# A new issue order on all four engines of a cross-attention and FP4 feed-forward kernel

## The chip, the core and the metric

One core of a Trainium2 chip runs the whole kernel. The metric is device microseconds (us) of one execution; lower is better. TensorE (PE), VectorE (DVE), ScalarE (ACT) and GpSimd (POOL) each run their own instruction list in order and meet only at semaphores.

## The reference

For each of 32 samples (128 rows of 128 numbers, with a context of 128 rows of 256):

```python
def reference(x, ctx, seq_len, b, w_gate, w_up, w_down):
    K, V = split(ctx)                                   # 128 and 128 columns
    logits = heads(layernorm(x)) * 8**-0.5 @ heads(K).T + b   # 16 heads of 8 columns
    logits = logits - 1e12 * (key >= seq_len)
    x = x + softmax(logits) @ heads(V)
    y = layernorm(x)
    h = silu(fp4(y) @ fp4(w_gate).T) * (fp4(y) @ fp4(w_up).T)    # 352 columns
    return x + fp4(h) @ fp4(w_down).T
# fp4: per block of 16, scale = max|.|/6, values rounded to 0, .5, 1, 1.5, 2, 3, 4, 6
```

## The kernel before

All inputs are loaded to SBUF at the start, in three chunks. After that every engine runs `run_steps`: its own `step(t)` for t = -4 to 37, in which each operation is written for the sample `n = t + offset`. The kernel is a software pipeline written by hand: the order of the blocks inside a `step` and their offsets are the order of issue, and nothing reorders them. One step advances each of some ten samples by one stage.

The path of one sample, with the short names used below:

- **First norm**: DVE `bn_stats` and `bn_aggr` on x (stats1, aggr1); POOL `ln_var`, `ln_pow` (the power -0.5), `ln_slope`, `ln_shift`; ACT writes the normed q. One POOL group of four serves the first norm of one sample and the second norm of an older one.
- **Scores**: q, k and a masked q are split and turned by PE through one PSUM bank, `rows_ps`, which ACT empties. PE computes the scores of half of the heads into `s_ps`, DVE takes the row maxima (max0 for the first half, max1 for the second); the maxima go into the masked q by a DVE CAST and a subtraction. PE then computes the scores again, transposed and shifted, into `st_ps`; ACT takes the exponential of each half (exp0, exp1); PE weighs V (`weigh`).
- **Residual and second norm**: ACT copies the output, PE turns it, DVE takes a reciprocal and `o_norm`, POOL adds it to x (`x_all`), DVE does stats2 and aggr2, POOL the `ln_` group again, ACT writes the normed x into `g_in`.
- **FP4 and feed-forward**: DVE amax, scale, inv; POOL `g_scaled`; ACT `g_abs`; DVE `g_shifted` and `g_grid`; POOL `gq`; PE turns it, ACT copies `gq_t`; PE gate and up; ACT tanh; DVE `gated`, then h into `g_in`. The h of a sample is quantized in the same 480 columns as the x of the sample two later (`H_LAG` = 2), so amax of sample n+2 follows h of sample n. PE down closes the path and DVE adds its result to x; SP writes two samples per DMA.

Around the loop stand a start, in which the weights are quantized by the same operations in pieces between the first steps (w_step, 1152 columns), and an end, in which the last samples run out and PE issues filler matmuls (`keep_warm`).

Of the kernel before, what the change touches and what calls it, by code (L numbers as in the profile page):

```python
# [5 lines left out]
F32 = mybir.dt.float32  # L6
# [17 lines left out]
def cross_attention_fp4_ffn(nc, x, ctx, seq_len, key_bias, w_gate, w_up, w_down, out):  # L24
    B, S, U = x.shape
    DH = 8
# [31 lines left out]
    with ExitStack() as stack:  # L58
# [151 lines left out]
        FIRST_STEP, LAST_STEP = -4, B + 5  # L210
# [67 lines left out]
        def _(pool):  # L278
# [34 lines left out]
            def step(t):  # L313
                n = t - 3
                if in_grid(n):

                    wait(pool, grid_vec[G_GRID], n + 1)
                    wait(pool, gq_turned, n)
                    nc.gpsimd.tensor_tensor(blocks(gq[:, 0:G]), blocks(g_grid[:, :]), each_block(g_scale[:, :]), ALU.mult).then_inc(gq_pool, 1)  # L319
                n = t + 3  # L320
                if here(n):

                    wait(pool, q_act, n + 1)
                    wait(pool, qm_turned, n - 2)
                    copy(q_split[:, n % 3, :, 0:2, :], times(heads(q_f[:, n % 2, :]), 2)).then_inc(q_prep[Q_H], 1)
                    wait(pool, q_prep[Q_H], n + 1)
                    nc.gpsimd.tensor_tensor(q_split[:, n % 3, :, 2, :], heads(q_f[:, n % 2, :]), q_split[:, n % 3, :, 0, :].bitcast(F32),  # L327
                                            ALU.subtract).then_inc(q_prep[Q_L], 1)
                n = t - 2
                if in_grid(n):  # L330

                    wait(pool, grid_vec[G_INV], n + 1)
                    wait(pool, grid_vec[G_SHIFTED], n)
                    nc.gpsimd.tensor_tensor(blocks(g_scaled[:, :]), blocks(g_in[:, :]), each_block(g_inv[:, :]), ALU.mult).then_inc(grid_vec[G_SCALED], 1)  # L334
                n = t + 2
                if here(n):

# [3 lines left out]
                n = t  # L341
# [9 lines left out]
                if t == 1:  # L351

                    pool.wait_ge(w_vec[G_GRID], 1)
                    nc.gpsimd.tensor_tensor(blocks(w_raw[:, :]), blocks(w_grid[:, :]), each_block(w_scale[:, :]),
                                            ALU.mult).then_inc(w_pool, 1)
                n = t - 1
                if here(n):

                    wait(pool, res_vec[O_NORM], n + 1)
                    nc.gpsimd.tensor_tensor(x_all[:, n, :], o_norm[:, :], x_all[:, n, :], ALU.add).then_inc(res_vec[O_RES], 1)  # L360
                n = t + 4
                if in_norms(n):
# [5 lines left out]
                    nc.gpsimd.tensor_tensor(ln_var[:, :], ln_mv[:, :, 1], eps[:, :].broadcast_to((P, 2)), ALU.add).then_inc(ln_pool[POW_EPS], 1)  # L368

                    wait(pool, ln_pool[POW_EPS], n + 1)  # L370
                    wait(pool, slope_pool, n)
                    nc.gpsimd.tensor_tensor(ln_pow[:, :], ln_var[:, :], half_neg[:, :].broadcast_to((P, 2)), ALU.pow).then_inc(ln_pool[POW_ROOT], 1)  # L372

# [4 lines left out]
                    if n == 0:  # L378
                        pool.wait_ge(signs_vec, 4)
                    nc.gpsimd.tensor_tensor(ln_slope[:, :, :], ln_pow[:, :].unsqueeze(1).broadcast_to((P, 2, 2)), ln_signs[:, n],  # L380
                                            ALU.mult).then_inc(slope_pool, 1)

# [6 lines left out]
        def _(act):  # L389
# [7 lines left out]
            def step(t):  # L397
                n = t - 1
# [5 lines left out]
                n = t  # L404
# [5 lines left out]
                n = t - 2  # L410
# [9 lines left out]
                n = t + 3  # L420
                if here(n):

                    wait(act, shift_pool, n + 1)
                    wait(act, q_prep[Q_L], n - 1)
                    nc.scalar.activation(q_f[:, n % 2, :], x_all[:, n, :], ACT.Identity, bias=ln_shift[:, LN1:LN1 + 1],
                                         scale=ln_slope[:, 0, LN1:LN1 + 1]).then_inc(q_act, 1)
                n = t - 1
                if here(n):

                    wait(act, pv_done, n + 1)  # L430
                    wait(act, o_turned, n)
                    copy(o_cols[:, :], o_ps[:, 0, :]).then_inc(o_kept, 1)
                n = t
                if here(n):

# [442 lines left out]
```

## Time and profile before

| | us |
|---|---|
| three runs | 286.28, 290.3, 292.41 |
| median of the runs | 290.3 |
| the profiled execution | 288.42 |
| its span in the trace | 286.6 |
| PE, DVE, ACT, POOL busy | 249.5, 241.6, 218.0, 193.4 |
| TensorE clock granted, mean | 0.994 |

The span has three parts: about 50 us until all stages are filled, then some 195 us of equal steps, then about 40 us in which the pipeline empties. An engine's rows are in the order of issue; a row's start less the start of the row ahead of it is what the instruction ahead cost the engine, and that can be less than its duration, since neighbours overlap.

### The profile page before, as it was taken

The numbers are of one execution on the slowest core, as the hardware profiler recorded it, in microseconds if no ns is written. First come the engines' busy times: TensorE is split into PE (matmuls) and PEld (weight loads), VectorE is DVE, ScalarE is ACT, GpSimd is POOL, SyncE is SP. The second block draws the span as 40 slices with busy tenths as digits, with TensorE's granted clock in tenths as the row PEclk, the third lists the DMA queues.
The fourth block names the chain that finished last, engine by engine and source line by source line (L and its number), as shares of the span: only waits on it lengthen the run. The fifth ranks groups of instructions, "written<-read, shape, count | busy, mean of one in ns | idle before, by whom it ended". The sixth has DMA issues, their size and how long they took to land. (4 is left out here: it accounts for less than half of the span.)

```text
span 286.6 us, 9314 instructions
## 1 busy us (share of the span) xinstructions
PE 249.5 (87%) x3291; PEld 194.5 (68%) x3291; DVE 241.6 (84%) x608; ACT 218.0 (76%) x426; POOL 193.4 (67%) x400
## 2 busy tenths in 40 slices
PE   0699786889999999999999999999999999876985
PEld 0598674667777776777777777777777777655775
DVE  5454577999999999999999999999999999867551
ACT  2415678999999998999999999999999998773230
POOL 5613556777777777777777777777777776665331
PEclk9999999999999999999999999999999999999799
DMA  4996000000000000000000000000000000000000
GB/s 123 317 327 192 2 3 1 2 2 0 3 22 3 18 2 22 2 19 2 22 3 18 2 23 2 21 1 22 3 21 0 21 3 22 0 22 0 22 18 21
DMA packets 11582, 9.55 MB, mean 33 GB/s; under 512 B 720, under 2 KB 10768, under 8 KB 11536
## 3 DMA queue, kind: packets, MB, share of 16 engines
q1 hardware_dynamic: 11536, 8.95, 10.5%
q8 instruction: 27, 0.44, 0.7%
q14 instruction: 19, 0.16, 0.2%
HBM read 6.85 MB, written 2.10 MB: 31 GB/s over the span
## 5 line engine op out<-in xcount | busy, mean ns | idle before, releaser
L709 PEld LDWEIGHTS s_ps<-k_rows,q_rows 26*128 26x128 f32 x512 | 34.5, 190 | 24.0 <-ACT k_rows L391 15.6
L699 PE MATMUL rows_ps<-ident_f,q_split 128*128 128x128 f32 x256 | 41.0, 284 | 8.6 <-POOL q_split L327 8.6
L368 POOL TENSOR_TENSOR ln_var<-ln_mv,eps 128x2 f32<-128x2 f32 x37 | 17.3, 468 | 43.4 <-DVE ln_mv L677 36.0
L709 PE MATMUL s_ps<-k_rows,q_rows 26*128 26x128 f32 x512 | 43.5, 288 | 3.1 <-DVE neg_max L580 1.5
L580 DVE TENSOR_REDUCE neg_max<-s_ps 128x8 f32<-128x1024 f32 x32 | 39.0, 1219 | 7.7 <-PE s_ps L709 7.7
L403 ACT ACTIVATE probs<-st_ps 128x1024 f32<-128x1024 f32 x32 | 32.7, 1023 | 13.8 <-PE st_ps L713 13.8
L713 PE MATMUL st_ps<-qm_rows,k_rows 28*128 28x128 f32 x512 | 42.4, 283 | 0.0
L334 POOL TENSOR_TENSOR g_scaled<-g_in,g_inv 128x480 f32<-128x480 f32 x34 | 34.1, 1004 | 11.3 <-DVE g_inv L545 9.4
L613 DVE TENSOR_REDUCE neg_max<-s_ps 128x8 f32<-128x1024 f32 x32 | 37.3, 1167 | 4.2 <-PE s_ps L709 4.2
L438 ACT ACTIVATE probs<-st_ps 128x1024 f32<-128x1024 f32 x32 | 32.8, 1026 | 9.0 <-PE st_ps L713 9.0
L832 PE MATMUL gate_ps<-w_gate_t,gq_t 128*128 128x352 f32 x64 | 27.7, 514 | 13.6 <-ACT gq_t L391 13.6
L319 POOL TENSOR_TENSOR gq<-g_grid,g_scale 128x480 f32<-128x480 bf16 x34 | 34.1, 1004 | 6.3 <-DVE g_grid L553 6.3
L725 PE MATMUL o_ps<-probs,v_pad 128*32 128x128 f32 x1024 | 34.6, 276 | 2.6 <-ACT probs L403 2.5
L699 PEld LDWEIGHTS rows_ps<-ident_f,q_split 128*128 128x128 f32 x256 | 28.9, 143 | 10.7 <-issue 8.6
L713 PEld LDWEIGHTS st_ps<-qm_rows,k_rows 28*128 28x128 f32 x512 | 33.5, 185 | 1.2 <-issue 1.2
L725 PEld LDWEIGHTS o_ps<-probs,v_pad 128*32 128x32 f32 x1024 | 26.0, 109 | 7.0 <-ACT probs L403 3.9
L391 ACT ACTIVATE gq_t<-gate_ps 128x512 f32<-128x512 f32 x34 | 20.2, 593 | 12.3 <-PE gate_ps L815 12.3
L372 POOL TENSOR_TENSOR ln_pow<-ln_var,half_neg 128x2 f32<-128x2 f32 x37 | 26.0, 702 | 2.9
L538 DVE TENSOR_REDUCE g_inv<-g_in 128x30 f32<-128x480 f32 x34 | 22.2, 653 | 6.3 <-ACT g_in L418 3.3
L767 PE MATMUL up_ps<-w_down_t,gq_t 128*128 128x128 f32 x192 | 27.5, 280 | 0.0
L845 PE MATMUL up_ps<-w_up_t,gq_t 128*128 128x352 f32 x64 | 26.6, 498 | 0.3
L551 DVE SCALAR_TENSOR_TENSOR g_shifted<-g_abs,g_scaled 128x480 f32<-128x480 bf16 x34 | 21.9, 644 | 5.6 <-ACT g_abs L463 5.6
(94 smaller groups left out, 593.7 us busy)
## 6 DMA issues: line engine op xcount, KB each, us to landing
kv_all<-in_ctx_dram SPq DMA_DIRECT2D x1, 3072.0 KB, 21.0
out_dram<-x_all SPq DMA_DIRECT2D x16, 128.0 KB, 1.8
kv_all<-in_ctx_dram SPq DMA_DIRECT2D x1, 768.0 KB, 7.2
x_all<-in_x_dram SPq DMA_DIRECT2D x1, 384.0 KB, 5.3
kv_all<-in_ctx_dram SPq DMA_DIRECT2D x1, 256.0 KB, 3.6
w_raw<-in_L_ffn_w_down_dram SPq DMA_DIRECT2D x1, 176.0 KB, 4.1
x_all<-in_x_dram SPq DMA_DIRECT2D x1, 128.0 KB, 2.2
w_raw<-in_L_ffn_w_gate_dram SPq DMA_DIRECT2D x1, 128.0 KB, 3.3
```

The source lines that it names most:

```text
L319: nc.gpsimd.tensor_tensor(blocks(gq[:, 0:G]), blocks(g_grid[:, :]), each_block(g_scale[:, :]), ALU.mult).then_inc(gq_pool, 1)
L334: nc.gpsimd.tensor_tensor(blocks(g_scaled[:, :]), blocks(g_in[:, :]), each_block(g_inv[:, :]), ALU.mult).then_inc(grid_vec[G_SCALED], 1)
L403: nc.scalar.activation(probs[:, n % 2, 1], st_ps[:, :, :, :].rearrange("p e i q -> p (e i) q"), ACT.Exp).then_inc(exp_done[1], 1)
L438: nc.scalar.activation(probs[:, n % 2, 0], st_ps[:, :, :, :].rearrange("p e i q -> p (e i) q"), ACT.Exp).then_inc(exp_done[0], 1)
L580: nc.vector.tensor_reduce(neg_max[:, 0:HC], scores, AX_X, ALU.max, negate=True).then_inc(max_vec[MAX0], 1)
L613: nc.vector.tensor_reduce(neg_max[:, HC:H], scores, AX_X, ALU.max, negate=True).then_inc(max_vec[MAX1], 1)
L699: last = nc.tensor.transpose(rows_ps[:, i, :], src[:, 4 * i:4 * i + 4].rearrange("p h s d -> p (h s d)").bitcast(F32), ident_f[:, :])
L709: last_s = nc.tensor.matmul(s_ps[:, e, i, :], q_rows[at, n % 2, i, :], k_rows[at, n % 3, i, :], start=True, stop=True)
L713: last_t = nc.tensor.matmul(st_ps[:, e, i, :], k_rows[at, m % 3, i, :], qm_rows[at, i, :], start=True, stop=True)
L725: last = nc.tensor.matmul(o_ps[32 * i:32 * i + 32, 0, c * P:(c + 1) * P], v_pad[:, p, i, 64 * e + 32 * c:64 * e + 32 * c + 32], probs[:, p ...
L767: last = nc.tensor.matmul(down_ps, gq_t[:, 1 + c, :], w_down_t[:, c, :], start=(c == 0), stop=(c == IC - 1))
L832: nc.tensor.matmul(gate_ps[:, 0:I], gq_t[:, 0, :], w_gate_t[:, 0:I], start=True, stop=True).then_inc(gate_done, 1)
```

## The change

Each engine's blocks are put into another order, with other offsets where an operation moves across the border of a step (`FIRST_STEP`, `LAST_STEP` grow to -6 and 39). No operation of the samples is added, removed or resized. PE's fillers at the end are called in each step from t = 33 on; with two steps more and four or five calls of 8 a step they grow from 160 to 224. On ACT `g_abs` and tanh move ahead of exp1. On PE up moves one step later, behind the first half of scores, down comes first, the turn of k and gate last. On DVE max0 of the sample after next comes late in the step, the second norm's pieces stand between max1, CAST and the subtraction, and h comes behind `gated` with `g_grid` between. On POOL `g_scaled` and `x_all` follow each other, ahead of the q split and the `ln_` group, and the weights' last product comes one step later.

```diff
-        FIRST_STEP, LAST_STEP = -4, B + 5
+        FIRST_STEP, LAST_STEP = -6, B + 7
...
 # GpSimd, end of the step
+                n = t - 2
+                    nc.gpsimd.tensor_tensor(blocks(g_scaled[:, :]), blocks(g_in[:, :]), each_block(g_inv[:, :]), ALU.mult).then_inc(grid_vec[G_SCALED], 1)
                 n = t - 1
                     nc.gpsimd.tensor_tensor(x_all[:, n, :], o_norm[:, :], x_all[:, n, :], ALU.add).then_inc(res_vec[O_RES], 1)
+                n = t + 3
+                    copy(q_split[:, n % 3, :, 0:2, :], times(heads(q_f[:, n % 2, :]), 2)).then_inc(q_prep[Q_H], 1)
...
 # ScalarE, head of the step
+                n = t - 2
+                    nc.scalar.activation(g_abs[:, :], g_scaled[:, :], ACT.Abs, scale=ROUND_FACTOR).then_inc(grid_abs, 1)
+                n = t - 3
+                    nc.scalar.activation(th[:, :], gate_ps[:, 0:I], ACT.Tanh, scale=0.5).then_inc(tanh_done, 1)
+                n = t
                     nc.scalar.activation(probs[:, n % 2, 1], st_ps[:, :, :, :].rearrange("p e i q -> p (e i) q"), ACT.Exp).then_inc(exp_done[1], 1)
...
 # VectorE
-                n = t - 4
+                n = t - 3
                     nc.vector.scalar_tensor_tensor(g_in[:, U:G], gated[:, :], 0.5, up_ps[:, 0:I], ALU.mult, ALU.mult).then_inc(ffn_vec[F_H], 1)
+                n = t + 2
+                    nc.vector.tensor_reduce(neg_max[:, 0:HC], scores, AX_X, ALU.max, negate=True).then_inc(max_vec[MAX0], 1)
+                n = t - 1
+                if n == -4:
                     w_step(G_AMAX, G_SCALE, G_INV)
+                if n == -3:
+                    w_step(G_SCALED)
+                if n == -1:
+                    w_step(G_SHIFTED, G_GRID)
...
 # TensorE: up, one step later, behind the first half of the scores
+                n = t - 4
+                    wait(pe, ffn_vec[F_H], n)
+                    wait(pe, out_vec, n - H_LAG)
+                    wait(pe, gq_kept, n + 1)
+                    nc.tensor.matmul(up_ps[:, 0:I], gq_t[:, 0, :], w_up_t[:, 0:I], start=True, stop=True).then_inc(up_done, 1)
```

VectorE in a full step before, from stats1 to scale (`neg_max` at L580 is max0; `g_in` is h, `g_inv` at L538 is amax, `ln1_stats` and `ln2_stats` belong to the two norms):

```order
L646 BN_STATS ln1_stats<-x_all 128x6
L652 TENSOR_TENSOR x_all<-up_ps,x_all 128x128
L660 BN_AGGR ln_mv<-ln1_stats 128x2
L668 BN_STATS ln2_stats<-x_all 128x6
L551 SCALAR_TENSOR_TENSOR g_shifted<-g_abs,g_scaled 128x480
L677 BN_AGGR ln_mv<-ln2_stats 128x2
L553 SCALAR_TENSOR_TENSOR g_grid<-g_abs,g_shifted 128x480
L688 SCALAR_TENSOR_TENSOR gated<-th,gate_ps 128x352
L580 TENSOR_REDUCE neg_max<-s_ps 128x8
L588 SCALAR_TENSOR_TENSOR g_in<-gated,up_ps 128x352
L538 TENSOR_REDUCE g_inv<-g_in 128x30
L543 TENSOR_SCALAR g_scale<-g_inv 128x30
```

VectorE in a full step of the change, from stats2 to inv (`neg_max` at L646 is max0):

```order
L604 BN_STATS ln2_stats<-x_all 128x6
L609 CAST q_split<-neg_max 128x2x2x4
L615 BN_AGGR ln_mv<-ln2_stats 128x2
L620 TENSOR_TENSOR q_split<-neg_max,q_split 128x2x2x4
L561 SCALAR_TENSOR_TENSOR g_shifted<-g_abs,g_scaled 128x480
L629 SCALAR_TENSOR_TENSOR gated<-th,gate_ps 128x352
L563 SCALAR_TENSOR_TENSOR g_grid<-g_abs,g_shifted 128x480
L640 SCALAR_TENSOR_TENSOR g_in<-gated,up_ps 128x352
L646 TENSOR_REDUCE neg_max<-s_ps 128x8
L548 TENSOR_REDUCE g_inv<-g_in 128x30
L670 BN_AGGR ln_mv<-ln1_stats 128x2
L553 TENSOR_SCALAR g_scale<-g_inv 128x30
L555 RECIPROCAL g_inv<-g_scale 128x30
```

aggr2 now ends ahead of `g_shifted`, not between it and `g_grid`; a max stands between h and amax, aggr1 between amax and scale, `gated` between `g_shifted` and `g_grid`.

GpSimd in a full step of the change, from the `ln_` group to the next one (before, the q split stood between `gq` and `g_scaled`, and `k_split` and `v_pad` between `g_scaled` and `x_all`):

```order
L371 TENSOR_TENSOR ln_var<-ln_mv,eps 128x2
L377 TENSOR_TENSOR ln_pow<-ln_var,half_neg 128x2
L387 TENSOR_TENSOR ln_slope<-ln_pow,ln_signs 128x4
L393 TENSOR_TENSOR ln_shift<-ln_slope,ln_mv 128x2
L324 TENSOR_TENSOR gq<-g_grid,g_scale 128x480
L329 TENSOR_TENSOR k_split<-kv_all,k_split 128x16x8
L303 TENSOR_SCALAR v_pad<-kv_all 128x8x2x8
L346 TENSOR_TENSOR g_scaled<-g_in,g_inv 128x480
L351 TENSOR_TENSOR x_all<-o_norm,x_all 128x128
L303 TENSOR_SCALAR q_split<-q_f 128x16x16
L362 TENSOR_TENSOR q_split<-q_f,q_split 128x16x8
```

The q split now runs directly ahead of the `ln_` group.

TensorE, the last five rows before (`gate_ps<-ident_f,gq` turns the last h, `w_down_t` is the last down, `ident_b` are fillers):

```order
L815 MATMUL gate_ps<-ident_f,gq 128x128 x4
L738 MATMUL s_ps<-ident_b 128x128 x16
L767 MATMUL up_ps<-w_down_t,gq_t 128x128 x3
L738 MATMUL s_ps<-ident_b 128x128 x32
L58 UNCONDITIONAL_BRANCH
```

and in the change:

```order
L833 MATMUL gate_ps<-ident_f,gq 128x128 x4
L749 MATMUL s_ps<-ident_b 128x128 x8
L759 MATMUL up_ps<-w_down_t,gq_t 128x128 x3
L749 MATMUL s_ps<-ident_b 128x128 x96
L58 UNCONDITIONAL_BRANCH
```

Behind the last down stand 96 fillers in place of 32, ahead of it 8 in place of 16.

## Rows read from the trace of the kernel before

**Rows 1.** Busy time by stretch: start:end, length, then busy us (instructions) of each engine
```profile
140.00:180.00 40.00, 38.00 (x537) 29.05 (x536) 39.07 (x99) 36.50 (x74) 30.59 (x61) 1.00 0.05 12
```

**Rows 2.** Waits from 100 to 240 us: total us, times, longest
```profile
PEld gate_ps L832 <- ACT gq_t L391: 12.7, 20, 0.6
```

**Rows 3.** Timeline of VectorE in one step: start us, us, engine, line, operation
```profile
150.21 0.51 DVE L588 SCALAR_TENSOR_TENSOR g_in<-gated,up_ps 128x352 f32<-128x352 f32 x1
150.81 0.65 DVE L538 TENSOR_REDUCE g_inv<-g_in 128x30 f32<-128x480 f32 x1
151.50 0.18 DVE L543 TENSOR_SCALAR g_scale<-g_inv 128x30 f32<-128x30 f32 x1
151.72 0.34 DVE L545 RECIPROCAL g_inv<-g_scale 128x30 f32<-128x30 f32 x1
...
153.21 0.38 DVE L624 CAST q_split<-neg_max 128x16 fp32r<-128x16 f32 x1
...
154.19 0.17 DVE L660 BATCH_NORM_AGGREGATE ln_mv<-ln_stats 128x2 f32<-128x6 f32 x1
154.35 0.29 DVE L668 BATCH_NORM_STATS2 ln_stats<-x_all 128x6 f32<-128x128 f32 x1
154.56 0.64 DVE L551 SCALAR_TENSOR_TENSOR g_shifted<-g_abs,g_scaled 128x480 f32<-128x480 bf16 x1
155.12 0.17 DVE L677 BATCH_NORM_AGGREGATE ln_mv<-ln_stats 128x2 f32<-128x6 f32 x1
155.24 0.66 DVE L553 SCALAR_TENSOR_TENSOR g_grid<-g_abs,g_shifted 128x480 bf16<-128x480 bf16 x1
```

**Rows 4.** Timeline of GpSimd in the same step
```profile
152.14 1.00 POOL L334 TENSOR_TENSOR g_scaled<-g_in,g_inv 128x480 f32<-128x480 f32 x1
153.10 0.45 POOL L339 TENSOR_TENSOR k_split<-kv_all,k_split 128x128 fp32r<-128x128 f32 x1
...
153.87 0.46 POOL L360 TENSOR_TENSOR x_all<-o_norm,x_all 128x128 f32<-128x128 f32 x1
155.44 0.51 POOL L368 TENSOR_TENSOR ln_var<-ln_mv,eps 128x2 f32<-128x2 f32 x1 [1.12 <-DVE ln_mv L677]
156.03 0.70 POOL L372 TENSOR_TENSOR ln_pow<-ln_var,half_neg 128x2 f32<-128x2 f32 x1
...
157.09 0.20 POOL L384 TENSOR_TENSOR ln_shift<-ln_slope,ln_mv 128x2 f32<-128x2 f32 x1
```

**Rows 5.** Timelines at 28 to 30 us, where the other engine is idle
```profile
28.10 0.18 DVE L624 CAST q_split<-neg_max 128x16 fp32r<-128x16 f32 x1
29.01 0.19 POOL L368 TENSOR_TENSOR ln_var<-ln_mv,eps 128x2 f32<-128x2 f32 x1 [0.92 <-DVE ln_mv L660]
```

**Rows 6.** Timeline of ScalarE in the same step: tanh, exp1 and, behind the masked q's copy, `g_in`
```profile
154.06 0.46 ACT L469 ACTIVATE th<-gate_ps 128x352 f32<-128x352 f32 x1
...
155.92 1.02 ACT L403 ACTIVATE probs<-st_ps 128x1024 f32<-128x1024 f32 x1 [0.40 <-PE st_ps L713]
...
157.32 0.49 ACT L418 ACTIVATE g_in<-x_all,ln_shift,ln_slope 128x128 f32<-128x128 f32 x1
```

**Rows 7.** Timeline of VectorE, start of the kernel
```profile
31.03 1.36 DVE L551 SCALAR_TENSOR_TENSOR w_shifted<-w_abs,w_scaled 128x1152 f32<-128x1152 bf16 x1 [2.11 <-ACT w_abs L479]
```

**Rows 8.** Timeline of VectorE, amax of samples 1, 28, 31 and 33, and one h
```profile
49.91 0.65 DVE L538 TENSOR_REDUCE g_inv<-g_in 128x30 f32<-128x480 f32 x1 [0.73 <-ACT g_in L418]
...
244.15 0.65 DVE L538 TENSOR_REDUCE g_inv<-g_in 128x30 f32<-128x480 f32 x1
...
263.84 0.65 DVE L538 TENSOR_REDUCE g_inv<-g_in 128x30 f32<-128x480 f32 x1 [0.96 <-ACT g_in L418]
...
270.11 0.52 DVE L588 SCALAR_TENSOR_TENSOR g_in<-gated,up_ps 128x352 f32<-128x352 f32 x1 [1.50 <-PE up_ps L767]
...
276.04 0.65 DVE L538 TENSOR_REDUCE g_inv<-g_in 128x30 f32<-128x480 f32 x1
```

**Rows 9.** Timeline of TensorE, last row
```profile
283.63 1.95 PE L738 MATMUL s_ps<-ident_b 128*128 128x128 bf16 x32
```

More of the change, by code:

```diff
@@ L321, in step @@
                 if here(n):
[L323 to L336, printed above, removed]
                     wait(pool, k_high, n + 1)
@@ L419, in step @@
                                          scale=ln_slope[:, 0, LN2:LN2 + 1]).then_inc(xn_act, 1)
[L420 to L432, printed above, removed]
@@ L470, in step @@
[L470 to L480 removed]
+                n = t + 4
                 if here(n):
@@ new lines, in step @@
+                n = t + 4
+                if here(n):
+                    wait(act, shift_pool, n + 1)
+                    wait(act, q_prep[Q_L], n - 1)
+                    nc.scalar.activation(q_f[:, n % 2, :], x_all[:, n, :], ACT.Identity, bias=ln_shift[:, LN1:LN1 + 1],
+                                         scale=ln_slope[:, 0, LN1:LN1 + 1]).then_inc(q_act, 1)
+                n = t - 2
+                if n == 0:
+                    act.wait_ge(w_turned, 2)
+                    copy(w_gate_t[:, :], gate_ps[:, 0:IP]).then_inc(w_kept, 1)
+                    copy(w_up_t[:, :], up_ps[:, 0:IP]).then_inc(w_kept, 1)
+                    act.wait_ge(w_turned, 3)
+                    copy(w_down_t[:, :, :].rearrange("p c n -> p (c n)"), gate_ps[:, 0:IP]).then_inc(w_kept, 1)
@@ L634, in step @@
                 if here(n):
+                    wait(dve, scores_done[1], n + 1)
+                    wait(dve, max_vec[NM_L], n)
+                    nc.vector.tensor_reduce(neg_max[:, HC:H], scores, AX_X, ALU.max, negate=True).then_inc(max_vec[MAX1], 1)
+                n = t - 1
+                if here(n):
+                    wait(dve, res_vec[O_RES], n + 1)
+                    wait(dve, res_vec[LN2_AGGR], n)
+                    nc.vector.bn_stats(ln2_stats[:, :], x_all[:, n, :]).then_inc(res_vec[LN2_STATS], 1)
@@ L740, in step @@
             def step(t):
+                n = t - 6
+                if here(n):
+                    wait(pe, gq_kept, n + H_LAG + 1)
+                    wait(pe, out_vec, n)
+                    wait(pe, ffn_vec[F_H], upto(n + 2))
+                    for c in range(IC):
+                        last = nc.tensor.matmul(down_ps, gq_t[:, 1 + c, :], w_down_t[:, c, :], start=(c == 0), stop=(c == IC - 1))
+                    last.then_inc(down_done, 1)
+                if t >= B + 1:
+                    keep_warm(8)
                 n, m = t + 1, t - 1
@@ L760, in step @@
                     keep_busy(10)
-                n = t - 6
-                if here(n):
-                    wait(pe, gq_kept, n + H_LAG + 1)
-                    wait(pe, out_vec, n)
-                    for c in range(IC):
-                        last = nc.tensor.matmul(down_ps, gq_t[:, 1 + c, :], w_down_t[:, c, :], start=(c == 0), stop=(c == IC - 1))
-                    last.then_inc(down_done, 1)
-                if t >= B + 1:
-                    keep_warm(8)
                 n = t - 1
```

312 lines of the change are left out of this document (156 added, 156 removed).

## The prediction

> **What bounds the kernel now.** I read first the busy time by stretch. In the middle of the run VectorE is busy 39.07 of 40 us, ScalarE 36.50, GpSimd 30.59 [rows 1]. TensorE's 38.00 says less, since its rows overlap; the waits say more. Its weight loads stand 12.7 us behind the copy of `gq_t` between 100 and 240 us, in 20 waits [rows 2]: 0.64 us of slack a step from that one cause. So VectorE is the bound there, and the next question is whether its time is work or waiting inside its own order. The timeline of one step answers that. From amax of sample 1 at 49.91 to that of sample 28 at 244.15 [rows 8] the 27 steps take 7.19 us each. Where two neighbours have nothing to do with each other, the second starts ahead of the first one's end: aggr2 starts 0.56 us after `g_shifted`, which lasts 0.64, so 0.08 is saved. Where the second needs the first's result, the overlap is lost and some 0.04 to 0.09 us come on top: amax starts 0.60 us after h, which lasts 0.51. These are the reader's two cases, and the change is mostly a matter of how many neighbours are of the second.
>
> **The step, part by part.** No operation is added or removed, so the step's term is the lost overlaps. Against "duration less 0.08" the rows show these excesses [rows 3]: h to amax 0.60 - 0.43 = 0.17; amax to scale 0.69 - 0.57 = 0.12; scale to inv 0.22 - 0.10 = 0.12; aggr1 to stats2 0.16 - 0.09 = 0.07, where stats2 waits for `x_all`, which ends at 153.87 + 0.46 = 154.33 [rows 4]; aggr2 to `g_grid` 0.12 - 0.09 = 0.03. Sum 0.51 us. In the new order h and amax have a max of over 1 us between them (gain 0.17), amax and scale have aggr1 (gain 0.09, since aggr1 covers 0.09 of 0.12), stats2 stands behind max1 (gain 0.07), `g_grid` behind `gated` (gain 0.03). Scale and inv still touch. CAST, aggr2 and the subtraction now stand in a row with one short instruction between dependants: lost 0.03. Net gain 0.33, which would make a step 6.86 us.
>
> Against it stands one new cost that the rows do show. CAST lasts 0.18 us where GpSimd is idle [rows 5] and 0.38 here; it ends at 153.59, just after `k_split` of GpSimd, 153.10 + 0.45 = 153.55 [rows 3, 4]. In the new order CAST meets the second half of the q split, also 0.45 us by the kind of operation and size (128x128, as `k_split`), which by my placing starts with it: CAST then takes up to 0.48. Cost 0 to 0.1; I take 0.1, as the row shows CAST losing.
>
> Is the rest ready in time? Three chains were placed on a step that starts with `o_norm`.
> - GpSimd: inv ends 0.47 ahead of the start; `g_scaled` starts 0.08 later (152.14 after 151.72 + 0.34), lasts 1.00, `x_all` 0.46 [rows 3, 4]: x is ready at 1.07. stats2 is due behind `o_norm` and max1, at 1.28. Slack 0.2.
> - The second norm: aggr2 ends at 155.29, `ln_shift` at 157.29 [rows 3, 4], 2.0 us. Behind it ScalarE writes `g_in` and then, in order, all that is left of its step up to `g_abs` of the next: 36.50/40 of 7.19 is 6.56 us a step [rows 1], of which exp1 and the masked q's copy (157.32 - 155.92 = 1.40) and tanh (0.46) [rows 6] come outside: 4.7. `g_shifted` waits for that `g_abs`. The chain closes over two steps, with one VectorE step in it: T + 2.0 + 4.7 is at most 2T, so T is at least 6.7, and with 0.1 for the hops 6.8.
> - TensorE: up, one step later, now stands between the first half of the scores and the turn of the masked q and holds that up by its own length; down leaves the place behind that turn for the head of the step. TensorE has no more work than before, and its slack of 0.64 us [rows 2] covers the shift. gate as the last piece feeds tanh only in the next step, and `gated` is due over 2 us into that step: nothing lost. `k_split` on ScalarE, `k_split` and `v_pad` on GpSimd and the q split have a step's lead or a third buffer each; the writes of the result are 16 as before and leave behind the same VectorE add, one per two steps. No other queue is touched.
>
> So VectorE stays the bound at 6.86 + 0.1, rounded up to **6.97 us a step**, 0.22 less than now; the ends of this are 6.86 (CAST at no cost) and 7.05 (the slacks of 0.1 to 0.2 used up by half). 27 x 0.22 = 5.9 us.
>
> **The two ends.** At the start max0 of the third sample stands behind two weight passes on VectorE, of 1.36 us each [rows 7], and the second half of its scores follow; in the new order it stands ahead of both. On the other side the weights' last GpSimd product moves behind the second norm, and the first q is scaled behind a copy of k. Between a gain of 4.5 and a loss of 1 I take a gain of 2.7, the 2.72 us of those passes. At the end amax of sample 31 to that of 33 takes 276.04 - 263.84 = 12.20 us [rows 8], with 1.50 us of waiting for TensorE in front of h at 270.11. The new order puts h on the pace of `gated`; aggr2 no longer stands behind `g_shifted` (0.64) either. But up now waits behind down and fillers. Between a gain of 3.5 and a loss of 1: I take 2.0, the wait of the row and one `g_shifted`, rounded down. Then the fillers: 32 of them end TensorE's list, from 283.63 for 1.95 us [rows 9], 0.061 each, while the last result leaves; TensorE ends at 285.58 and the span at 286.6 us. With 64 more it would end 3.9 us later, so the span grows by 2.9 (the fillers' end becomes the span's) to 3.9 us (the 1.0 us behind them stays). I take 3.2, near the lower end, as the last transfer no longer follows the fillers.
>
> **Sum.** 288.4 (the profiled execution) - 5.9 - 2.7 - 2.0 + 3.2 = **281 us**. That execution lies 0.65% under the median of the runs, 290.3, which spread from 286.28 to 292.41; 2% is about what a measurement can tell from no change.
>
> **Rivals.**
> - *Slower: `g_grid` waits for GpSimd's power.* Both engines at SBUF together already cost time here: `ln_var` takes 0.51 us beside `g_grid` and 0.19 alone, and ends at 155.95, 0.05 after `g_grid` (155.90) [rows 3 to 5]. In the new order `ln_var` would run into `g_shifted` in this way and end 0.05 after it; `ln_pow` starts 0.08 later and lasts 0.70 [rows 4], so it ends 0.83 after `g_shifted`. `g_grid` is due 0.35 after `g_shifted`'s end, behind `gated`. If a running `ln_pow` stops it as `k_split` stops CAST, it waits 0.36 (its lead-in passes) to 0.48 us. A step is then 7.33 to 7.45, 27 x 0.20 = 5.5 us more than now in the middle of that; `ln_slope` in turn waits for `g_grid`, which eats the tail's gain; the start's 2.7 and the fillers stay: 288.4 + 5.5 - 2.7 + 3.2 = **294 us**. It decides from a wait of 0.2 us on. For it: both instructions read SBUF, and the engines were seen stopping each other in both directions. Against it: `ln_pow` handles two numbers a row, and no row shows such a short reader held up or holding for 0.7 us. The Trainium skill has this as a rule (page "SBUF — State Buffer", section "Who interferes with whom"): a VectorE instruction with two SBUF inputs and a GpSimd instruction that reads SBUF exclude each other, and the one that issues first holds the shared port for its whole length. By that rule, 294; the trace agrees as far as `ln_var` (0.51 against 0.19) and CAST (0.38 against 0.18) go.
> - *No gain in the step: the second norm's chain sets it.* Its bound of 6.8 has short hops in it; were each of its ten ScalarE instructions 0.04 later, the chain would close at 7.2. Then only the ends count: 288.4 - 4.7 + 3.2 = **287 us**. For it: ScalarE's order now has one long piece waiting for `ln_shift` at its head. Against it: ScalarE has 0.6 us of idle time a step.
>
> **Chances.** Forecast 0.52 (own range 276 to 286), port 0.28 (289 to 297), chain 0.15 (284 to 290), rest 0.05. The forecast's range comes from 6.86 to 7.05 us a step (-3.0 and +2.2) and the two ends. The range that holds 8 in 10 is 276 to 294: it leaves out the port's upper half and gains at every point at once. Faster by over 2% (under 282.6): two thirds of the forecast and a little of the rest, 0.38. Slower by over 2% (over 294.2): not quite half of the port's case, 0.12. Within 2%: 0.50.
>
> **What the profile will show.** Right: VectorE steps of 6.9 to 7.05 us without gaps, `g_grid` at 0.66 us. CAST 0.4 to 0.5. The third sample's scores 2 to 3 us earlier. A last row of TensorE of 96 fillers and 5.5 to 6 us that ends the span. For the port: `g_grid` of over 0.9 us, ending just behind `ln_pow`, and `ln_slope` long. For the chain: an idle time of VectorE ahead of `g_shifted`, released by `g_abs`, with ScalarE waiting for `ln_shift`. Idle time ahead of stats2 would break the first slack, ahead of h the third. I would be wrong altogether if TensorE's rows closed up without gaps.

## The result and the profile after

The changed kernel takes 271.55 us in the median of its runs (270.16 to 275.59), the kernel before 289.34 over its four; the ratio, taken without the one slow run of each kernel, is 0.940, with a 95% interval of 0.927 to 0.954. The forecast was 281 us. The profiled execution of the changed kernel took 270.16 us with a span of 268.4, which is 18.2 less than the span before. The amax rows that cut the run into stretches before [rows 8] have these counterparts. Timeline of VectorE in the changed kernel, amax of samples 2, 28 and 33 (start in us, duration, engine, line, operation, output and input):

```profile
51.61 0.64 DVE L548 TENSOR_REDUCE g_inv<-g_in 128x30 f32<-128x480 f32 x1
...
226.89 0.64 DVE L548 TENSOR_REDUCE g_inv<-g_in 128x30 f32<-128x480 f32 x1
...
255.01 0.65 DVE L548 TENSOR_REDUCE g_inv<-g_in 128x30 f32<-128x480 f32 x1
```

In the kernel before, amax of sample 2 stands here:

```profile
57.09 0.65 DVE L538 TENSOR_REDUCE g_inv<-g_in 128x30 f32<-128x480 f32 x1
```

I cut at sample 2 and not at sample 1 as the forecast did, because the changed kernel has a stop of 3.70 us between the two that belongs to the start. On the forecast's own cuts the start is 9.1 us shorter (amax of sample 1 at 40.81 instead of 49.91), the 27 steps 8.2 and the tail from sample 31 to 33 1.8 (10.41 instead of 12.20).

| stretch | before, us | after, us | difference | forecast |
|---|---|---|---|---|
| start, to amax of sample 2 | 57.09 | 51.61 | -5.5 | -2.7 |
| 26 steps, amax 2 to 28 | 187.06 | 175.28 | -11.8 (0.45 a step) | -5.9 over 27 (0.22 a step) |
| tail, amax 28 to 33 | 31.89 | 28.12 | -3.8 | -2.0 (from 31 on) |
| amax 33 to the span's end | 10.56 | 13.39 | +2.8 | +3.2 |

One step of VectorE in the changed kernel, from the cast to the next scale; it answers to [rows 3]:

```profile
149.26 0.17 DVE L609 CAST q_split<-neg_max 128x16 fp32r<-128x16 f32 x1
149.38 0.18 DVE L615 BATCH_NORM_AGGREGATE ln_mv<-ln_stats 128x2 f32<-128x6 f32 x1
149.47 0.35 DVE L620 TENSOR_TENSOR q_split<-neg_max,q_split 128x16 fp32r<-128x16 f32 x1
149.75 0.64 DVE L561 SCALAR_TENSOR_TENSOR g_shifted<-g_abs,g_scaled 128x480 f32<-128x480 bf16 x1
150.31 0.51 DVE L629 SCALAR_TENSOR_TENSOR gated<-th,gate_ps 128x352 f32<-128x352 f32 x1
150.75 0.64 DVE L563 SCALAR_TENSOR_TENSOR g_grid<-g_abs,g_shifted 128x480 bf16<-128x480 bf16 x1
151.31 0.51 DVE L640 SCALAR_TENSOR_TENSOR g_in<-gated,up_ps 128x352 f32<-128x352 f32 x1
151.75 1.21 DVE L646 TENSOR_REDUCE neg_max<-s_ps 128x8 f32<-128x1024 f32 x1
152.88 0.63 DVE L548 TENSOR_REDUCE g_inv<-g_in 128x30 f32<-128x480 f32 x1
153.44 0.16 DVE L670 BATCH_NORM_AGGREGATE ln_mv<-ln_stats 128x2 f32<-128x6 f32 x1
153.55 0.18 DVE L553 TENSOR_SCALAR g_scale<-g_inv 128x30 f32<-128x30 f32 x1
```

GpSimd beside it, which answers to [rows 4]: the second half of the q split and the first two parts of the norm.

```profile
149.32 0.46 POOL L362 TENSOR_TENSOR q_split<-q_f,q_split 128x128 fp32r<-128x128 f32 x1
149.74 0.70 POOL L371 TENSOR_TENSOR ln_var<-ln_mv,eps 128x2 f32<-128x2 f32 x1
150.52 0.70 POOL L377 TENSOR_TENSOR ln_pow<-ln_var,half_neg 128x2 f32<-128x2 f32 x1
```

Three things are to be read here. Next to each other, `g_shifted`, `gated`, `g_grid`, h and the maximum all start 0.07 to 0.08 us ahead of the end of the one before: nobody waits for a neighbour. The cast is down to 0.17 us from 0.38 [rows 3], but the subtraction is up from 0.17 to 0.35, and it ends at 149.82, right behind GpSimd's second half (149.78). And `g_grid` lasts its usual 0.64 us although `ln_pow` runs from 150.52 to 151.22 over it, while `ln_var` is stretched to 0.70 and ends at 150.44, behind `g_shifted` (150.39).

Means over the rows between 90 and 220 us say which instructions gave the time back (from each start to the next start, before and after): h 0.63 and 0.43; amax 0.69 and 0.57; cast 0.29 and 0.13; the two aggregates 0.14 and 0.10 each; the two statistics 0.21 and 0.18 each; the attention sums' reciprocal 0.16 and 0.11; against that the subtraction 0.09 and 0.27, the two maxima 1.11 and 1.13 each, `g_shifted` 0.56 and 0.58. Together that is about -0.4 of the -0.45 us; all the others are within 0.02. Why the maxima cost more was not tested.

### The profile page after: what moved, and what is told of

Read it like the earlier page. It is cut to its first block and busy times, and to the rows that moved or that the text cites. A ratio compares the mean times of both kernels' runs of the same rounds, so it can differ in the third digit from the quotient of the medians.

```text
span 268.4 us, 9529 instructions
## 1 busy us (share of the span) xinstructions
PE 247.1 (92%) x3355; PEld 196.4 (73%) x3355; DVE 232.8 (87%) x608; ACT 215.0 (80%) x426; POOL 197.4 (74%) x400
## 5 line engine op out<-in xcount | busy, mean ns | idle before, releaser
L710 PEld LDWEIGHTS rows_ps<-ident_f,q_split 128*128 128x128 f32 x256 | 29.7, 143 | 22.8 <-issue 19.7
L720 PE MATMUL s_ps<-k_rows,q_rows 26*128 26x128 f32 x512 | 42.4, 282 | 2.9 <-ACT k_rows L400 2.2
L646 DVE TENSOR_REDUCE neg_max<-s_ps 128x8 f32<-128x1024 f32 x32 | 38.8, 1214 | 2.7 <-PE s_ps L720 2.7
L598 DVE TENSOR_REDUCE neg_max<-s_ps 128x8 f32<-128x1024 f32 x32 | 38.9, 1216 | 2.0 <-PE s_ps L720 2.0
L736 PE MATMUL o_ps<-probs,v_pad 128*32 128x128 f32 x1024 | 35.4, 280 | 1.5 <-ACT probs L424 1.5
L759 PEld LDWEIGHTS up_ps<-w_down_t,gq_t 128*128 128x128 f32 x192 | 26.3, 191 | 7.2 <-ACT gq_t L400 0.8
L377 POOL TENSOR_TENSOR ln_pow<-ln_var,half_neg 128x2 f32<-128x2 f32 x37 | 28.1, 760 | 2.9
L561 DVE SCALAR_TENSOR_TENSOR g_shifted<-g_abs,g_scaled 128x480 f32<-128x480 bf16 x34 | 22.6, 666 | 6.1 <-ACT g_abs L412 5.6
L781 PE MATMUL up_ps<-w_up_t,gq_t 128*128 128x352 f32 x64 | 27.3, 509 | 0.0
L833 PE MATMUL gate_ps<-ident_f,gq 128*128 128x128 f32 x136 | 22.3, 286 | 5.4 <-POOL gq L324 4.7
L870 PE MATMUL gate_ps<-w_gate_t,gq_t 128*128 128x352 f32 x64 | 24.7, 468 | 0.9 <-ACT gq_t L400 0.5
```

Source lines behind the costliest of these rows:

```text
L598: nc.vector.tensor_reduce(neg_max[:, HC:H], scores, AX_X, ALU.max, negate=True).then_inc(max_vec[MAX1], 1)
L646: nc.vector.tensor_reduce(neg_max[:, 0:HC], scores, AX_X, ALU.max, negate=True).then_inc(max_vec[MAX0], 1)
L710: last = nc.tensor.transpose(rows_ps[:, i, :], src[:, 4 * i:4 * i + 4].rearrange("p h s d -> p (h s d)").bitcast(F32), ident_f[:, :])
L720: last_s = nc.tensor.matmul(s_ps[:, e, i, :], q_rows[at, n % 2, i, :], k_rows[at, n % 3, i, :], start=True, stop=True)
L736: last = nc.tensor.matmul(o_ps[32 * i:32 * i + 32, 0, c * P:(c + 1) * P], v_pad[:, p, i, 64 * e + 32 * c:64 * e + 32 * c + 32], probs[:, p ...
L759: last = nc.tensor.matmul(down_ps, gq_t[:, 1 + c, :], w_down_t[:, c, :], start=(c == 0), stop=(c == IC - 1))
```

## Experiments on the step

The edits below are shortened; most are given as orders of operations and not as code.

**h next to amax again.** The theory was the forecast's main term: a dependent neighbour costs VectorE.

```diff
-  g_grid, h, max0, amax        (VectorE's order of the change)
+  g_grid, max0, h, amax
```

> The changed kernel with one pair on VectorE exchanged: the first maximum stands ahead of h again, so that h and amax, which reads what h writes, are neighbours as before the change. Theory that a dependent neighbour costs VectorE 0.16 us (h start to amax start 0.60 before, 0.44 from h to the maximum after): the step rises by 0.15 to 0.20 us to about 6.92, the whole by 4.5 to 6 us (1.7 to 2.2%). Rival, that the step is shorter because of what the other engines deliver earlier and not because of the neighbours: the step stays within 0.04 us of 6.74, and an idle time ahead of amax or h shows where the 0.16 went.

Timeline of VectorE in this kernel:

```profile
151.51 0.50 DVE L646 SCALAR_TENSOR_TENSOR g_in<-gated,up_ps 128x352 f32<-128x352 f32 x1
152.12 0.65 DVE L548 TENSOR_REDUCE g_inv<-g_in 128x30 f32<-128x480 f32 x1
```

From h to its successor 0.61 us where the changed kernel has 0.44, and most steps take 6.93 us instead of 6.74. So this pair alone is worth 0.19 us a step, the same as in the kernel before [rows 3], and the theory holds. The whole came to 278.58 us, more than 27 x 0.19 explains: the profiled execution also has a stretch of low TensorE clock from 44 to 56 us (granted 0.50 to 0.66), of which more below. In the rows, an instruction starts 0.07 us ahead of the end of one that it does not depend on, and amax 0.11 us behind the end of h, which it reads. The Trainium skill (page "Perfetto Trace Analysis", section "Optimizing Scalar/DVE Operations") says that the write-acknowledgement half of an instruction's data-access latency overlaps with the next instruction; the 0.07 us agree with that.

**The cast behind its maximum.**

```diff
-  max1, stats2, CAST, aggr2, subtraction
+  max1, CAST, stats2, aggr2, subtraction
```

> The changed kernel with the cast of the maxima directly behind the second maximum, as before the change, and the second norm's statistics behind it. Theory that a reader that stands next to its writer is what costs on VectorE: maximum start to cast start rises from 1.33 less 0.20 to 1.25 or more and the step by 0.08 to 0.15 us, the whole by 2 to 4 us. Rival: the change's gain there is from the subtraction or the norm's parts, and the step stays within 0.04 us. A third reading: the subtraction, now 0.1 us earlier or later against GpSimd's second half of the q split (149.32 to 149.78 in the step read), changes its length by as much as the cast costs.

The pairs did what the theory says: from max1 to its successor it takes 0.11 us longer, from stats2 to its successor 0.13, and only the cast gives 0.04 back. Yet the step is 6.76 against 6.75 us (means from sample 4 to 28; the whole 272.52 us). The subtraction gave the 0.2 us back: it now comes late enough to last 0.16 us instead of 0.32 in the mean. The third reading is the right one, and it says more than I had asked: 0.2 us of VectorE's step was there to be spent, although VectorE shows no idle time.

**The second half of the q split made short.**

```diff
-  q_split[:, n % 3, :, 2, :]   = q_f - high part       (128x128)
+  q_split[:, n % 3, :, 2, 0:1] = q_f - high part       (128x16)
```

> The changed kernel with GpSimd's second half of the q split (the low part, 128x128, 0.46 us) cut to one column in eight; the other seven columns of q's low part are left at zero, so q is rounded. Theory that the subtraction of the maxima on VectorE (0.35 us in the changed kernel, 0.17 us in the start-up) waits for that GpSimd operation: the subtraction takes 0.17 to 0.20 us in the steps, and VectorE's step falls from 6.74 us by 0.10 to 0.18, the whole by 2.7 to 4.9 us, if no other engine takes over at once. Rival: the subtraction is long by itself or for another neighbour, and stays at 0.35 us; the step does not move.

The subtraction falls from 0.32 us (mean) to 0.17 and the step from 6.74 to 6.65; the median of the whole is 267.23 us. The subtraction is held by that GpSimd instruction. The step gains 0.09 of the 0.15; in some steps `g_shifted` now starts later behind the subtraction (0.16 us in one, 0.10 in the next), and I did not follow that further.

**The same work, but earlier.**

```diff
   GpSimd, one step:
-  g_scaled, x_all, q split 1, q split 2, ln_var ...
+  q split 1, g_scaled, x_all, q split 2, ln_var ...
```

> The changed kernel with the first half of the q split on GpSimd ahead of the product with inv, into GpSimd's idle time of 0.77 us, so that the second half ends some 0.3 to 0.4 us earlier in the step and nothing is computed less. Theory that VectorE's subtraction is held until that second half ends: the subtraction falls from 0.32 us to about 0.17 and the step from 6.74 to about 6.65, as in the run with the short second half, the whole by about 2.5 us (0.9%). Rival: the product with inv, then up to 0.15 us later, passes its delay on through ScalarE's magnitudes to VectorE's shifted values, and the step stays or grows.

GpSimd's second half and VectorE's cast and subtraction in this kernel:

```profile
147.82 0.46 POOL L362 TENSOR_TENSOR q_split<-q_f,q_split 128x128 fp32r<-128x128 f32 x1
148.11 0.21 DVE L609 CAST q_split<-neg_max 128x16 fp32r<-128x16 f32 x1
148.35 0.19 DVE L620 TENSOR_TENSOR q_split<-neg_max,q_split 128x16 fp32r<-128x16 f32 x1
```

The second half is over at 148.28 and the subtraction, from 148.35, is short. The step is 6.67 us, the whole 268.59. Nothing is left out here, so this is a gain to keep. It is 0.07 us a step and not the 0.15 by which the subtraction became shorter; 0.05 went to the second maximum, whose successor stats2 now starts later.

**The reciprocal of the scale, later.** The last pair of dependent neighbours on VectorE, parted.

```diff
-  scale, inv, reciprocal of the attention sums
+  scale, reciprocal of the attention sums, inv
```

> The changed kernel with the reciprocal of the attention sums between the scale and its reciprocal, so that the last pair of dependent neighbours on VectorE is parted (scale start to inv start 0.21 us). Theory of the neighbours: the step falls by 0.05 to 0.10 us, the whole by 1.5 to 3 us. Rival: GpSimd's product with inv, which waits 0.77 us for it in each step, comes later by the 0.11 us of the moved instruction and passes it on, or ScalarE, which has no idle time over 0.17 us in a step, sets the step: no gain or a loss of up to 0.1 us in each step.

The three instructions take 0.54 us together instead of 0.59, as the theory of neighbours says, and the step is still longer, 6.80 us (the whole 274.83). The rows of GpSimd and VectorE show where it went:

```profile
149.99 0.46 POOL L362 TENSOR_TENSOR q_split<-q_f,q_split 128x128 fp32r<-128x128 f32 x1
150.03 0.47 DVE L620 TENSOR_TENSOR q_split<-neg_max,q_split 128x16 fp32r<-128x16 f32 x1
```

The subtraction lasts 0.47 us and ends at 150.50, again 0.05 behind the second half (150.45). In the changed kernel it starts 0.15 us into that instruction, here 0.04, and its end is what stays put: 0.04 us behind GpSimd's there, 0.05 here. So the changed kernel's step is a ring over both engines: inv releases GpSimd's `g_scaled`, behind it come `x_all` and the two halves of the q split, and these hold the subtraction and with it everything VectorE does up to the next inv. From inv to `g_shifted` the ring takes 2.73 us (147.02 to 149.75 in the step read) and on to the next inv 4.01 (153.76). Whatever delays inv's end costs its full length (here it starts 0.12 us later behind the scale and lasts 0.06 less, and the step grew by 0.05); whatever lies between inv and the subtraction is free up to 0.2 us. That explains the free cast above, too.

## Experiments on the two ends

**The weights' passes first.** The forecast's term for the start, taken back.

```diff
-  max0 of sample 2, w_shifted, w_grid
+  w_shifted, w_grid, max0 of sample 2
```

> The changed kernel with VectorE's two passes over the weights (1.35 and 1.50 us) put back ahead of the third sample's first maximum, as before the change. The forecast's term for the start: the third sample's amax, now at 51.61 us, comes 2.7 us later, the rest is unchanged, the whole 2.7 us longer. Rival, that the start is shorter because TensorE reached its higher clock 11 us earlier and this move was worth little: under 1 us. Third possibility: the maximum was idle behind the scores anyway (0.80 us ahead of it), so that 1.9 us at most are lost.

Timeline of VectorE in this kernel:

```profile
25.15 1.36 DVE L561 SCALAR_TENSOR_TENSOR w_shifted<-w_abs,w_scaled 128x1152 f32<-128x1152 bf16 x1 [1.11 <-ACT w_abs L503]
26.55 1.36 DVE L563 SCALAR_TENSOR_TENSOR w_grid<-w_abs,w_shifted 128x1152 bf16<-128x1152 bf16 x1
27.82 1.22 DVE L648 TENSOR_REDUCE neg_max<-s_ps 128x8 f32<-128x1024 f32 x1
29.80 1.22 DVE L598 TENSOR_REDUCE neg_max<-s_ps 128x8 f32<-128x1024 f32 x1 [0.16 <-PE s_ps L720]
```

And in the changed kernel:

```profile
24.84 1.23 DVE L646 TENSOR_REDUCE neg_max<-s_ps 128x8 f32<-128x1024 f32 x1 [0.80 <-PE s_ps L720]
25.98 1.35 DVE L561 SCALAR_TENSOR_TENSOR w_shifted<-w_abs,w_scaled 128x1152 f32<-128x1152 bf16 x1
27.36 1.50 DVE L563 SCALAR_TENSOR_TENSOR w_grid<-w_abs,w_shifted 128x1152 bf16<-128x1152 bf16 x1
...
29.48 1.23 DVE L598 TENSOR_REDUCE neg_max<-s_ps 128x8 f32<-128x1024 f32 x1
```

The first maximum comes 3.0 us later, the second only 0.3, because VectorE has to do first maximum and passes ahead of it in either order. The third sample's amax stands at 51.85 instead of 51.61 us, and the whole takes 271.54. The forecast's 2.7 us were not there.

**TensorE's gap in the start, put back and taken out.** The kernel before had TensorE idle for 1.19 us ahead of its first k turn; the change, which splits k first on ScalarE and GpSimd, has no such gap.

```diff
   changed kernel, behind the first q turn:
-  10 filler products
   kernel before, behind the first q turn:
-  10 filler products
+  20 filler products
```

> The changed kernel without the ten filler products that stand between the first q turn and the first k turn: TensorE then idles for about 1 us there, as it did before the change (1.19 us ahead of the first k turn, behind which its rows stayed at the 1.2 GHz level until about 23 us; without that gap they reach 2.4 GHz at 11.9 us). Theory that the gap kept the clock low: ten fillers take 1.27 us and not 0.73 until about 20 us again, and the third sample's amax comes 2 to 3 us later. Rival: the clock rises at the same time as in the changed kernel, and nothing moves by more than 0.5 us.

> The kernel before the change with ten more filler products between the first q turn and the first k turn, which fill the 1.19 us in which TensorE idled there. Theory that this gap kept the clock low: the rows of ten fillers fall to 0.73 us from about 12 us on, and the third sample's amax comes 2 to 3 us earlier (57.09 to 54 or 55), with the steps unchanged at 7.2 us. Rival: the clock's rise has another cause, the fillers stay at 1.27 us until 22 us, and the kernel gains nothing.

Timeline of TensorE, the ten fillers behind the first k turn and the ten behind the next q turn. The changed kernel:

```profile
11.90 0.74 PE L744 MATMUL up_ps<-ident_b 128*128 128x128 bf16 x10
...
14.93 0.72 PE L744 MATMUL up_ps<-ident_b 128*128 128x128 bf16 x10
```

With the gap put back:

```profile
10.91 1.09 PE L710 MATMUL rows_ps<-ident_f,k_split 128*128 128x128 f32 x4 [0.78 <-POOL k_split L329]
11.79 1.27 PE L744 MATMUL up_ps<-ident_b 128*128 128x128 bf16 x10
...
17.00 1.27 PE L744 MATMUL up_ps<-ident_b 128*128 128x128 bf16 x10
...
19.02 0.73 PE L744 MATMUL up_ps<-ident_b 128*128 128x128 bf16 x10
```

The kernel before, with its gap and without it:

```profile
11.96 1.11 PE L699 MATMUL rows_ps<-ident_f,k_split 128*128 128x128 f32 x4 [1.19 <-POOL k_split L339]
...
22.22 1.27 PE L733 MATMUL up_ps<-ident_b 128*128 128x128 bf16 x10
24.18 0.73 PE L733 MATMUL up_ps<-ident_b 128*128 128x128 bf16 x10
```

```profile
12.91 1.27 PE L733 MATMUL up_ps<-ident_b 128*128 128x128 bf16 x10
14.89 1.29 PE L733 MATMUL up_ps<-ident_b 128*128 128x128 bf16 x20
16.88 0.73 PE L733 MATMUL up_ps<-ident_b 128*128 128x128 bf16 x10
```

Twenty fillers take 2.31 us early in the kernel before and ten 1.27, so one more takes 0.104 us; later it is (1.29 - 0.73)/10 = 0.056. With 128 columns each these are the 1.2 and the 2.4 GHz level. The column of the granted clock reads 1.00 over all of it; only the durations show the lower level. A gap of 0.78 us in the changed kernel moves the rise from ahead of 11.90 us to between 17.00 and 19.02 and costs 2.6 us up to the third sample's amax (54.22 against 51.61); filling the gap in the kernel before brings the rise from behind 22.22 us to ahead of 14.89, where twenty fillers take 1.29 us, and the first amax forward by 3.4 us (38.30 against 41.73). The theory holds in both directions, with two limits. Taking out or adding the fillers changes the idle time and the number of products at once, and no run separates the two. And the rise also moves between executions: with fewer fillers at the end and the same start, ten fillers at 12.04 us still take 1.27 and twenty at 13.84 take 1.29. The whole is 272.60 us with the gap put back; the kernel before without its gap takes 285.85, a ratio of 0.993 (0.988 to 0.998) to the 286.45 measured beside it, so little of the 3.4 us arrives in the whole.

The kernel before kept only 1.0 us of that at the third sample (56.05 against 57.09). Busy times by stretch, from 40 to 52 us (us, then busy time and count of PE, PEld, DVE, ACT and POOL, granted clock, DMA share, GB/s):

```profile
40.00:44.00 4.00, 1.95 (x21) 1.36 (x19) 3.17 (x11) 3.43 (x9) 2.00 (x5) 1.00 0.01 2
44.00:48.00 4.00, 3.43 (x64) 2.65 (x60) 2.63 (x5) 2.82 (x7) 3.34 (x8) 0.66 0.01 4
48.00:52.00 4.00, 4.00 (x24) 3.10 (x21) 2.48 (x8) 2.66 (x5) 1.95 (x4) 0.50 0.00 0
```

Behind a stretch in which TensorE had little to do while the weights were turned (busy 1.95 of 4 us), its clock fell to the 1.2 GHz level. Such a fall appears in some executions and not in others: from 40 to 44 us the changed kernel's granted clock is 0.67, and with fewer fillers at the end, which leaves the start as it is, it is 1.00, with TensorE busy 2.48 us there. What decides between them was not found. A fall also goes with the longer start in two of the runs above (granted clock 0.50 to 0.67 between 44 and 56 us with h next to amax and with the cast moved).

**The magnitudes of the weights, earlier.** In the kernel before, VectorE waits for ScalarE ahead of its passes [rows 7], 2.12 us with the gap filled; the changed kernel has no such wait. Built on the kernel before with the gap filled:

```diff
-  if t == 0:  w_abs            (ScalarE, behind the copy of k's rows)
+  if t == -1: w_abs
```

> The kernel before the change with the gap on TensorE filled by ten fillers, as in the run before, and ScalarE's magnitudes of the weights one step earlier, into its idle 1.44 us. Theory that the rest of the start's gain, which neither the clock nor the order of the passes against the maximum explains, is VectorE's 2.12 us of waiting for these magnitudes ahead of its passes (the changed kernel has no such wait): against the run with the gap filled the first sample's amax comes 1.5 to 2.1 us earlier, from 38.30 to about 36.5. Rival: the second maximum waits for something else, and the gain is under 0.5 us.

VectorE's first pass, with the gap filled and then with the magnitudes earlier as well:

```profile
27.60 1.36 DVE L551 SCALAR_TENSOR_TENSOR w_shifted<-w_abs,w_scaled 128x1152 f32<-128x1152 bf16 x1 [2.12 <-ACT w_abs L479]
```

```profile
24.73 1.32 DVE L551 SCALAR_TENSOR_TENSOR w_shifted<-w_abs,w_scaled 128x1152 f32<-128x1152 bf16 x1
```

The first amax moves from 38.30 to 36.43 us and the third from 56.05 to 54.27, 1.8 us; the whole takes 283.85. In the kernel before, the two moves are thus worth 5.3 of the 7.8 us by which the change is earlier at the first amax (41.73 and 33.90), but only 2.8 of the 5.5 at the third; between the two the clock falls in both of these runs. The rest, 2.5 and 2.7 us, was not isolated by a run. One part of it can be read from the rows of the last kernel, GpSimd's last product of the weights and VectorE's third cast:

```profile
30.75 2.15 POOL L354 TENSOR_TENSOR w_raw<-w_grid,w_scale 128x1152 f32<-128x1152 bf16 x1
31.18 1.75 DVE L624 CAST q_split<-neg_max 128x16 fp32r<-128x16 f32 x1
```

The cast lasts 1.75 us instead of 0.18 and ends 0.03 behind the product (32.90), as it did behind `k_split` in the full step; the first sample's `o_norm` comes only behind it. In the change the product stands one step later, and the third cast lasts 0.16 us. That would be up to 1.6 us of the rest; a run with the product alone moved does not exist, so this is read and not shown. The forecast had set the product's move on the side of the losses.

**The weights' transposes spread out.** The changed kernel has its one long stop of VectorE here:

```profile
45.76 0.26 DVE L686 RECIPROCAL o_inv<-o_ps 128x16 f32<-128x16 f32 x1 [3.70 <-PE o_ps L842]
```

```diff
   TensorE:  gate and up turned behind the last k turn of the step before,
             down behind the next weighted sum      (in the change: all ahead of turn gq)
   ScalarE:  copies of gate and up behind qm_rows, of down behind o_cols
             (in the change: all behind q_f)
```

> The changed kernel with the weights' transposes on TensorE and their copies on ScalarE spread over gaps one step ahead: gate and up behind the last k turn before them (TensorE idles 1.05 us there), their copies behind the copy of the masked rows (ScalarE idles 0.71 us there), down behind the weighted sum. Theory that the 3.70 us in which VectorE waits for the attention sums (42.0 to 45.76) come from these transposes and copies, which stand ahead of the turn of those sums: the wait falls by 2 to 3 us and the third sample's amax comes as much earlier, with the steps behind it unchanged; the whole 0.7 to 1.1% shorter. Rival: the turn then waits for GpSimd's products (gq ends at 41.2), and the wait falls by less than 1 us.

```profile
42.91 0.26 DVE L688 RECIPROCAL o_inv<-o_ps 128x16 f32<-128x16 f32 x1 [0.82 <-PE o_ps L841]
```

The wait falls from 3.70 to 0.82 us, the third amax from 51.61 to 48.76, and the whole to 267.80 us (267.32 to 267.86). In the profiled execution the clock stays at 1.00 here, where the changed kernel's was at 0.67 from 40 to 44 us. The run with fewer fillers, with the old place of the transposes and the clock at 1.00, tells the two apart:

```profile
45.35 0.26 DVE L686 RECIPROCAL o_inv<-o_ps 128x16 f32<-128x16 f32 x1 [2.81 <-PE o_ps L842]
```

So 0.9 of the 2.9 us by which the wait fell are the clock's, and 2.0 come from spreading the transposes.

**Fewer fillers at the end.**

```diff
-  if t >= B + 1: keep_warm(8)
+  if B + 1 <= t < B + 6: keep_warm(8)
```

> The changed kernel with TensorE's filler products stopped two steps earlier, so that 32 and not 96 stand behind the last down. The forecast's term for the end (64 more fillers, on the path because nothing but the last store runs beside them): the stretch from the last amax to the span's end falls from 13.39 us by 2.8 to 3.7 (64 x 0.058), the steps before it stay as they are, the whole by 1.0 to 1.4%. Rival: the last store ends the program whatever TensorE does, and the end moves by less than 0.5 us.

The last row of TensorE in the changed kernel, which answers to [rows 9], and in this one:

```profile
262.61 5.52 PE L749 MATMUL s_ps<-ident_b 128*128 128x128 bf16 x96
```

```profile
262.08 1.95 PE L749 MATMUL s_ps<-ident_b 128*128 128x128 bf16 x32
```

From the last amax (254.48) to the end of the span (264.8) it takes 10.3 us instead of 13.4; the whole takes 269.50. The fillers were on the path.

**Three together**: the weights' transposes spread out, the q split's first half ahead of `g_scaled`, and no fillers behind the last down.

> The changed kernel with the weights' transposes and copies moved ahead, the q split's first half ahead of the product with inv, and no filler products behind the last down. If the three are independent the gains add: 2 to 3 us at the start, 2 to 2.5 us over the steps and 3 us at the end, 7 to 8.5 us in all, about 263 us. Rival: with VectorE's step shorter, ScalarE's order sets it, and with the start shorter the fourth sample waits in the same place; then 4 to 5 us in all.

263.18 us (262.97 to 263.25), a ratio of 0.913 to the kernel before, interval 0.907 to 0.919, which lies wholly below the change's own 0.927 to 0.954. In spans it is 7.1 us against the changed kernel: 2.4 at the start, 1.6 over the steps (6.68 us each) and 3.1 behind the last amax. Alone they gave 2.9, 1.8 and 3.1, so the three nearly add up. This is the fastest of all that ran.

## Why the prediction was wrong, and where it was right

The forecast had the sign, but the gain was 18 us and not 7, and 271.55 lies below its range of 276 to 294. Of the 11 us between the forecast and the profiled execution, about 6 are the steps, 3 the start and 2 the tail.

- **VectorE as the bound, and overlaps as the currency.** The overlaps are right in kind. Of the 0.33 us, h to amax was put at 0.17 and measured 0.19 to 0.20; amax and aggr1 up to scale at 0.09, and amax's start to the next start alone fell by 0.12. The reciprocal of the sums and the first norm's statistics became 0.05 us shorter each, which I had not foreseen; why was not tested. The bound is right only in part: VectorE has no idle time, but what sets the changed kernel's step is the ring over VectorE and GpSimd.
- **The step's charge for the cast: the term of the step that failed most.** I added 0.10 us for meeting the q split, on top of the 0.38 that the cast already had, and 0.03 for the cast, aggr2 and the subtraction in a row. But [rows 5] had shown the cast alone at 0.18, so 0.2 us of this price was in the time before. In the new order the cast starts 0.06 us ahead of the q split's second half and escapes (-0.16 from start to start), and the subtraction pays instead (+0.18). The right charge for all three was 0.02, not 0.13, and the instruction that I named was the wrong one. That is about half of the 0.23 us by which the step was forecast too long.
- **The start's 2.7 us: the term that failed in mechanism.** The passes against the maximum are worth 0.2. Of the 5.5 that came, the clock and the wait for the weights' magnitudes are shown to matter (2.6 in the changed kernel for the first, 1.8 in the kernel before for the second); the rest stays open as said above. That wait of 2.11 us stood in the row that I quoted [rows 7], and the idle time ahead of the first k turn in the timeline of TensorE; I priced the two passes and left the waits out.
- **The tail's 2.0 us: near by luck.** The kernel before with the gap filled has the old order in the tail and takes 242.92 to 273.34, 30.4 us, from amax 28 to 33 with the granted clock at 1.00 throughout, and so does the one with earlier magnitudes. The profiled execution before took 31.9, with 0.57 from 266 to 270. So 1.5 of the 3.8 us are a disturbance of that one execution, and the 1.50 us of waiting that I counted for h [rows 8] were this, not the order: neither of the other two has such a wait there. From sample 31 to 33, which the forecast was made for, the order's part is 10.73 - 10.41 = 0.3 us; another 2.0 came from 28 to 31, of which it had said nothing.
- **The fillers' 3.2 us.** Right: +2.8 in the change, -3.1 when taken out.
- **The rival of the port.** It fell where it was placed: `g_grid` takes 0.65 us in the mean with `ln_pow` over it. It had the right cause, though. `ln_var` is held by `g_shifted` as it said (0.70 against 0.19), and the subtraction is held by the second half of the q split, which sets the step. By the Trainium skill's rule (page "SBUF — State Buffer", section "Who interferes with whom") a VectorE instruction with two inputs in SBUF and a GpSimd instruction that reads there exclude each other, and the first to issue keeps the port. The subtraction (0.35 and 0.47 us, ending 0.04 to 0.05 behind GpSimd) agrees. `ln_pow` does not, if the port is kept for an instruction's whole length: started first, it lasts 0.70 us and stops nobody. Started second it is held, as these rows of the changed kernel's start show:

```profile
38.47 0.66 DVE L563 SCALAR_TENSOR_TENSOR g_grid<-g_abs,g_shifted 128x480 bf16<-128x480 bf16 x1
```

```profile
38.57 1.12 POOL L377 TENSOR_TENSOR ln_pow<-ln_var,half_neg 128x2 f32<-128x2 f32 x1
```

  The casts of 0.38 and 1.75 us ended right behind GpSimd as well, and a cast reads one tile only; so two inputs are not what every row here has that was held.

- **The rival of the second norm's chain.** No idle time stands ahead of `g_shifted` in the steps; it fell.

## What to carry to other kernels

Before charging a move with the price of meeting another engine, look whether an instruction already pays it: compare its duration in the step with its duration where the other engine is idle, and ask who pays in the new order. An engine without idle time need not be the bound: here the wait for the other engine lay inside the row (0.35 us instead of 0.17), and then the ring over both engines decides what is free and what counts in full. At the start of a kernel read the waits before the work: here the filling of one idle microsecond on TensorE (3.4 us at the first amax) and one ScalarE operation placed earlier (1.9) were worth more than the order of 2.7 us of VectorE's work (0.2 at the third).

## What was not expected of the hardware

- A GpSimd power of 128x2 values (0.70 us) does not hold back a VectorE instruction with two SBUF inputs that starts 0.23 us behind it, while a GpSimd subtraction of 128x128 (0.46 us) holds one to its own end (0.35 us against 0.17).
- With ten fillers taken out and TensorE idle for 0.78 us at 10 us, its rows stayed at the 1.2 GHz level until 17 us or later, where they had left it ahead of 11.9 (ahead of 13.84 in another run), while the column of the granted clock read 1.00. In the middle of a run the same column did show the lower level, 0.50 over whole stretches of 4 us.
